# Four graph layers on eight cores: first layer's key and query rows in one bank, biases as products of TensorE, direct attention products for two graphs

### What is the reference?

```python
# x: (32, 256, 128), adj: (32, 256, 256) of 0 and 1
x = layernorm(x + gat8(x, adj))     # layer 0: 8 heads, leaky_relu(q_i + k_j + mask), softmax, heads @ fp_w + fp_b + x, sigmoid
x = layernorm(x + gin(x, adj))      # layer 1: relu(((1 + eps) x + adj x) W1 + b1) W2 + b2
x = layernorm(x + gin_rms(x, adj))  # layer 2: silu(rmsnorm((eps x + adj x) W1 + b1) * w) W2 + b2
x = layernorm(x + gat4(x, adj))     # layer 3: 4 heads of 32, leaky_relu(e_i + e_j), masked softmax
```

### What was edited?

Layer 0 computes the rows of all four graphs in one bank: graph g's eight queries and keys lie at rows 8g of each block of 32, through a shifted window of `Wqk`. The largest key, the offsets, the logits, the exponentials, the split and the turned keys of layer 0 are then made once for all graphs instead of four times. All four `xT` are loaded ahead of `fpw`. The biases of layers 1 and 2 are split into bf16 parts once and added by a product of TensorE into the bank of `project1` and `project2`; the eight additions `bias1` and `bias2` go, and the root mean square factor moves from `tanh2` and `residual2` to `gate`. Graphs 2 and 3 compute `attend3` with the attention weights as the stationary side, 33 columns for each product, straight to the output's layout, without `out3_T` and `turn_out3`. Ten products of zeros instead of nine stand at the head, `norm` gets a buffer for each graph, and `ORDER` is new for every engine: of the single steps, `norm/T` of graph 3 goes from ScalarE to VectorE, `norm/D` of graph 3 from VectorE to ScalarE, and `limits` of graph 0 from VectorE to GpSimd.

```diff
-DIRECT = ()
+DIRECT = (2, 3)
-QROWS = 2 * QUAD + H0
+QROWS = {0: KROW, 3: 2 * QUAD + H3}
...
-HEAD_FILLERS = 9
+HEAD_FILLERS = 10
...
-                    load_turned(0)
+                    for g in range(B):
+                        load_turned(g)
                     sp.dma_start(fpw_sb[:, :], fpw_in).then_inc(sig.fpw_loaded, 16)
-                    load_turned(1)
                     load_neighbours(0)
-                    for g in range(2, B):
-                        load_turned(g)
...
+                def rows0(_):
+                    out_bank = claim(0, "rows0")
+                    pe.wait_ge(sig.qk_ready, 1)
+                    for g in range(B):
                         pe.wait_ge(sig.xT_loaded[g], 16)
+                        first = H0 * (B - 1 - g)
+                        mm = pe.matmul(out_bank[:, 0:N], Wqk[:, first:first + P], xT[g][:, :], start=g == 0, stop=g == B - 1)
+                    mm.then_inc(sig.rows_done[0], 1)
...
+                def add_bias(out_bank, name):
+                    pe.wait_ge(sig.bias_ready, 1)
+                    pe.matmul(out_bank[:, 0:N], ones_rows[:, :], bias_parts(name).unsqueeze(1).broadcast_to([P, NB, P]),
+                              start=True, stop=False)
+
                 def project1(g):
                     out_bank = claim(g, "project1")
+                    add_bias(out_bank, "b12")
...
                 def project2(g):
                     out_bank = claim(g, "project2")
+                    add_bias(out_bank, "b22")
...
+                def attend3_direct(g):
+                    out_bank = claim(g, "attend3")
+                    pe.wait_ge(sig.V3_ready, g + 1)
+                    pe.matmul(out_bank[:, 0:NB * H3 * (D3 + 1)], zeros[:, 0:P], zeros[:, 0:NB * H3 * (D3 + 1)],
+                              start=True, stop=False)
+                    tiles = [tile for c in range(H3 // PAIR) for tile in parts(g, 3, c)]
+                    for h, m in tiles:
+                        pe.wait_ge(sig.weight_ready[3], part_count("vector", "weights", 3, g, h, m))
+                        for n in range(NB):
+                            k = (n * H3 + h) * (D3 + 1)
+                            mm = pe.matmul(out_bank[:, k:k + D3 + 1], Wt3[g % 2][:, m, h, n * P:(n + 1) * P],
+                                           V3[g % 2][:, m, h, 0:D3 + 1], start=False,
+                                           stop=(h, m) == tiles[-1] and n == NB - 1)
+                    mm.then_inc(sig.out3_done, 1)
...
                 def tanhs(g, b):
-                    act.wait_ge(sig.half_done, g + 1)
                     act.wait_ge(sig.gate_done[b], g + 1)
-                    nc.scalar.activation(tanh2[g % 2][:, b, :], gate[g % 2][:, b, :], ACT.Tanh,
-                                         scale=half_rms[g % 2][:, b:b + 1]).then_inc(sig.tanh_done[b], 1)
+                    nc.scalar.activation(tanh2[g % 2][:, b, :], gate[g % 2][:, b, :],
+                                         ACT.Tanh).then_inc(sig.tanh_done[b], 1)
...
                 def gates(g, b):
-                    dve.wait_ge(sig.sumsq_done[b], g + 1)
+                    dve.wait_ge(sig.half_done, g + 1)
...
-                    nc.vector.tensor_tensor(gate[g % 2][:, b, :], bank(g, "hidden2", b)[:, :], RMSW,
-                                            ALU.mult).then_inc(sig.gate_done[b], 1)
+                    nc.vector.scalar_tensor_tensor(
+                        out=gate[g % 2][:, b, :], in0=bank(g, "hidden2", b)[:, :], scalar=half_rms[g % 2][:, b:b + 1],
+                        in1=RMSW, op0=ALU.mult, op1=ALU.mult).then_inc(sig.gate_done[b], 1)
...
-                    for b in range(NB):
-                        last = nc.vector.scalar_tensor_tensor(
-                            out=y["D"][p][:, b, :], in0=bank(g, "project2")[:, b * P:(b + 1) * P],
-                            scalar=half_rms[p][:, b:b + 1], in1=x2b[p][:, b, :], op0=ALU.mult, op1=ALU.add)
-                    last.then_inc(sig.y["D"], 1)
+                    nc.vector.tensor_tensor(y["D"][g % 2][:, :, :],
+                                            bank(g, "project2")[:, 0:N].rearrange("p (b e) -> p b e", b=NB),
+                                            x2[g][:, :, :], ALU.add).then_inc(sig.y["D"], 1)
...
-                def bias_rest(g):
...
+                def bias_split(g):
+                    two_parts, low = biases[0:QUAD + 1, :], biases[0:1, :]
                     pool.wait_ge(sig.rows_loaded, 16)
+                    nc.gpsimd.tensor_tensor(two_parts, two_parts, upper_half(two_parts),
+                                            ALU.subtract).then_inc(sig.bias_rest, 1)
+                    pool.wait_ge(sig.bias_rest, 1)
+                    nc.gpsimd.tensor_tensor(low, low, upper_half(low), ALU.subtract).then_inc(sig.bias_ready, 1)
```

More of the change, by code:

```diff
@@ L49 @@
 ROWS = dict(fpb=P, b12=P, b22=P, b21=HID2, rmsw=HID2)
+BIASES = 2 * P + HID2
 ORDER = dict(
@@ L55 @@
     tensor="""
[L56 to L70, removed]
@@ L71 @@
-        3:spread3/0 2:attend3 3:values3 2:turn_out3 3:attend3 3:turn_out3""",
-    scalar="""
[L73 to L84, removed]
@@ L85 @@
-    vector="""
[L86 to L98, removed]
@@ new lines @@
+        0:fold_qk 0:rows0 0:fold_values/0 0:offsets0 0:fold_values/1 0:fold_qk3 0:values/1 0:turn_K0 0:fold_bias
+        0:spread0/1 0:spread0/0 0:values/2 0:spread0/2 0:values/0 0:values/3 1:values/1 0:spread0/3 1:values/3
+        0:attend/0 0:attend/1 1:values/0 1:spread0/0 0:attend/2 0:attend/3 1:spread0/2 1:spread0/1 2:values/1
+        0:attend/5 1:spread0/3 2:values/0 1:values/2 0:attend/4 2:values/2 2:spread0/3 1:attend/0 2:spread0/1
+        1:attend/1 1:attend/3 2:spread0/0 1:attend/2 1:attend/5 1:attend/4 3:spread0/2 3:values/1 3:values/3
@@ new lines @@
+        0:aggregate1 2:values/3 3:values/0 2:spread0/2 0:hidden1 3:values/2 3:spread0/3 3:spread0/1 2:attend/1
+        2:attend/0 0:project1 2:attend/2 1:aggregate1 2:attend/3 3:spread0/0 2:attend/4 2:attend/5 0:aggregate2
+        1:hidden1 0:hidden2/1 0:hidden2/0 1:project1 3:attend/0 3:attend/1 3:attend/3 3:attend/5 3:attend/4 3:attend/2
+        1:aggregate2 2:aggregate1 1:hidden2/1 2:hidden1 1:hidden2/0 0:turn_silu/0 2:project1 0:turn_silu/1 0:project2
+        3:aggregate1 2:aggregate2 3:hidden1 1:turn_silu/1 2:hidden2/0 3:project1 1:turn_silu/0 0:turn_x3 2:hidden2/1
@@ new lines @@
+        0:rows3 1:project2 3:aggregate2 0:offsets3 0:values3 3:hidden2/1 3:hidden2/0 0:turn_K3 1:turn_x3 2:turn_silu/0
+        2:turn_silu/1 1:rows3 2:project2 0:spread3/0 0:spread3/1 1:offsets3 3:turn_silu/0 3:turn_silu/1 1:turn_K3
+        3:project2 1:values3 1:spread3/1 2:turn_x3 2:rows3 0:attend3 2:offsets3 3:turn_x3 1:spread3/0 2:values3
+        0:turn_out3 3:rows3 2:turn_K3 3:offsets3 2:spread3/1 1:attend3 3:turn_K3 2:spread3/0 3:values3 1:turn_out3
+        3:spread3/1 3:spread3/0 2:attend3 3:attend3""",
@@ new lines @@
+    scalar="""
+        0:value_weights/0 0:exponentials0 0:value_weights/1 0:factors0 0:values/1 0:edges0/1 0:edges0/0 0:values/0
+        0:values/2 0:edges0/2 0:values/3 1:values/1 0:edges0/3 1:values/3 1:values/0 1:edges0/0 1:edges0/2 1:edges0/1
+        1:values/2 2:values/1 1:edges0/3 0:tanh0 2:values/0 2:edges0/1 2:values/2 2:edges0/3 2:edges0/0 0:norm/T
+        3:edges0/2 0:sum1 1:tanh0 3:values/1 3:values/3 2:edges0/2 2:values/3 3:values/0 0:relu1 3:edges0/3 1:norm/T
+        3:values/2 3:edges0/1 1:sum1 3:edges0/0 0:sum2 2:tanh0 1:relu1 0:squares/0 0:squares/1 2:norm/T 0:tanh2/0
+        1:sum2 0:tanh2/1 2:sum1 1:squares/1 3:tanh0 2:relu1 1:squares/0 0:silu_T/0 0:silu_T/1 1:tanh2/1 3:sum1
+        1:tanh2/0 2:sum2 3:relu1 2:squares/0 1:silu_T/1 1:silu_T/0 0:x3_T 2:squares/1 3:sum2 2:tanh2/0 0:values3
+        2:tanh2/1 0:exponentials3 3:squares/1 3:squares/0 1:x3_T 2:silu_T/0 2:silu_T/1 0:factors3 3:tanh2/1 3:tanh2/0
+        0:edges3/1 3:silu_T/0 3:silu_T/1 1:exponentials3 1:factors3 0:edges3/0 2:x3_T 1:edges3/1 1:values3 3:norm/D
+        0:out3_T 3:x3_T 2:exponentials3 1:edges3/0 2:factors3 2:values3 2:edges3/1 3:exponentials3 1:out3_T 2:edges3/0
+        3:factors3 3:values3 3:edges3/0 3:edges3/1""",
@@ new lines @@
+    vector="""
+        0:qk_weights 0:bias_terms/0 0:bias_terms/1 0:kmax0 0:bias_terms/2 0:logits0 0:bias_terms/3 0:qk3_weights
+        0:weights0/1 0:bias0 0:weights0/0 1:limits 0:weights0/2 0:head_sum/0 0:weights0/3 0:head_sum/1 1:weights0/0
+        1:weights0/1 0:head_sum/2 1:weights0/2 0:moments/T 1:weights0/3 1:head_sum/0 1:head_sum/1 1:head_sum/2
+        2:weights0/0 2:weights0/1 1:residual0 2:weights0/3 1:moments/T 2:weights0/2 3:weights0/2 0:residual1
+        0:moments/C 2:head_sum/0 0:norm/C 2:head_sum/1 2:head_sum/2 3:weights0/0 3:weights0/1 1:residual1 3:weights0/3
+        0:gate/0 1:moments/C 2:moments/T 0:gate/1 1:norm/C 3:head_sum/0 3:head_sum/1 3:head_sum/2 0:silu/0 0:silu/1
+        3:moments/T 2:residual1 2:moments/C 1:gate/1 3:norm/T 2:norm/C 1:gate/0 1:silu/1 0:residual2 1:silu/0
```

(151 more changed lines are left out.)

102 lines of the change are left out of this document (23 added, 79 removed).

### What does the profiler show before the change?

The page is one execution under the profiler, slowest core; times in us unless marked ns, Lnnn a source line. Parts: engine busy times, 40 slices in busy tenths (PEclk is TensorE's granted clock), DMA queues, the critical chain, the costliest instruction groups (busy, mean ns, idle before and its releaser), DMA issues.

```text
span 131.4 us, 2714 instructions; the slowest of 8 cores (130.4 to 131.4 us)
## 1 busy us (share of the span) xinstructions
PE 119.2 (91%) x794; PEld 90.9 (69%) x794; DVE 116.5 (89%) x387; ACT 91.3 (70%) x223; POOL 54.2 (41%) x95
## 2 busy tenths in 40 slices
PE   6969999999999999999999999999999998976710
PEld 2568664896599759988799879778498555554400
DVE  6716799999999999999999989779799999999981
ACT  4002599999999799696822766674899984798500
POOL 2000564029119640883065358734623525372350
PEclk9999999999999999999999999999999999999985
DMA  4899982000000000000000000000000000001012
GB/s 113 213 261 238 295 283 64 0 0 2 5 0 0 0 2 5 0 0 2 0 5 0 0 0 2 7 0 0 0 0 0 5 0 0 0 0 40 7 40 80
DMA packets 4574, 5.49 MB, mean 42 GB/s; under 512 B 336, under 2 KB 3920, under 8 KB 4560
## 3 DMA queue, kind: packets, MB, share of 16 engines
q1 hardware_dynamic: 4560, 5.32, 14.2%
HBM read 4.79 MB, written 0.52 MB: 40 GB/s over the span
## 4 chain that ended last, share of the span: by engine, by line
PE 69%; DVE 11%; DMA 6%; ACT 4%; issue 4%; POOL 3%; SPq 1%; POOLq 1%; DVEq 0%; ACTq 0%
PE bank L540 22%; PE bank L527 11%; PE bank L552 6%; DMA fpw_sb<-fpw 6%; PE bank L579 5%; PE bank L510 4%; PE bank L624 3%; DVE Wt L962 3%; PE bank L596 3%; PE bank L570 3%; PE bank L561 3%; DVE x L1014 2%; PE bank L488 2%; PE bank L458 2%; POOL row_R L1161 1%
## 5 line engine op out<-in xcount | busy, mean ns | idle before, releaser
L727 ACT ACTIVATE Wt<-bank,minus_E,E 128x256 f32<-128x256 f32 x96 | 45.7, 571 | 0.6 <-PE bank L510 0.4
L962 DVE SCALAR_TENSOR_TENSOR Wt<-Wt,E,limit 128x256 f32<-128x256 f32 x96 | 41.8, 499 | 0.2 <-ACT Wt L727 0.2
L540 PEld LDWEIGHTS bank<-G,Wt 128*128 128x128 f32 x256 | 30.1, 192 | 2.0 <-issue 1.3
L540 PE MATMUL bank<-G,Wt 128*128 128x129 f32 x256 | 30.9, 275 | 0.0
L527 PE MATMUL bank<-Wp,xT 128*128 128x512 f32 x32 | 15.9, 605 | 0.0
L984 DVE SCALAR_TENSOR_TENSOR zsum<-bank,rden,zsum 128x128 f32<-128x128 f32 x56 | 15.5, 343 | 0.3
L1161 POOL TENSOR_TENSOR row_R<-row_R 40x256 f32<-40x256 f32 (+1 forms) x6 | 4.5, 755 | 19.3 <-ACT row_R L699 19.1
L683 ACT COPY G<-bank 128x512 f32<-128x512 f32 x16 | 9.2, 604 | 1.0 <-PE bank L527 1.0
L624 PE MATMUL bank<-Wt,V 128*64 128x256 f32 x64 | 9.6, 390 | 0.2 <-DVE Wt L962 0.2
L510 PE MATMUL bank<-row_R,select 72*128 72x256 bf16 x48 | 8.9, 277 | 0.8 <-POOL row_R L1164 0.8
L596 PEld LDWEIGHTS bank<-late_sb,silT 128*128 128x128 f32 x64 | 7.8, 191 | 1.0 <-issue 0.8
(11 more groups left out here) (145 smaller groups left out, 243.0 us busy)
## 6 DMA issues: line engine op xcount, KB each, us to landing
adjT<-adjT SPq DMA_DIRECT2D x4, 256.0 KB, 10.0
late_sb<-late SPq DMA_DIRECT2D x1, 833.0 KB, 12.2
rows_sb<-row_pack SPq DMA_DIRECT2D x1, 704.0 KB, 10.4
xT<-xT SPq DMA_DIRECT2D x4, 128.0 KB, 7.3
fpw_sb<-fpw SPq DMA_DIRECT2D x1, 512.0 KB, 7.3
x_in<-x SPq DMA_DIRECT2D x4, 128.0 KB, 11.1
out<-x SPq DMA_DIRECT2D x4, 128.0 KB, 2.0
fold_sb<-fold SPq DMA_DIRECT2D x1, 320.0 KB, 4.9
```

What stands on the lines that cost most here:

```text
L540: mm = pe.matmul(out_bank[:, k:k + GV], Wt[p][:, m, h, n * P:(n + 1) * P], G[p][:, m, h, :], start=m == 0, stop=m == NB - 1)
L727: nc.scalar.activation(weight_buffer[s][p][:, m, h, :], bank(g, f"spread{s}", c)[:, k * N:(k + 1) * N], ACT.Relu, scale=E[s][p][:, m, h:h ...
L962: nc.vector.scalar_tensor_tensor(out=w, in0=w, scalar=E2[s][p][:, m, h:h + 1], in1=limit[g][:, m, :], op0=ALU.add, op1=ALU.min).then_inc(s ...
```

### How long did it take before?

| | |
|---|---|
| median of 3 runs | 133.16 us (133.12 to 133.18) |
| profiled execution | 133.2 us; span of its slowest core 131.4 us |
| spans of the eight cores | 130.4 to 131.4 us, mean granted clock 0.981 to 0.992 |
| PE busy | 119.2 us (91%) |
| DVE busy | 116.5 us (89%) |
| ACT busy | 91.3 us (70%) |
| POOL busy | 54.2 us (41%) |

### Did it help?

The edit cost 1.6% of the run time.

The changed kernel takes 135.12 us (134.87 to 135.85, 4 runs) against 133.14 us before: the ratio is 1.016, with a 95% interval of 1.012 to 1.020. It is slower by 1.6%, where 1.8% faster was forecast.

The account below looks back on a forecast made before the run. TensorE was taken to bound about 10 to 100 us, VectorE close behind, then VectorE's weights and the last graphs' short chains. Sum: 133.2 - 0.8 (TensorE) + 0.5 (`fpw`) - 1.2 (VectorE) - 1.0 (tail) = 130.7 us, range 128.9 to 132.8.

Parts of the forecast that it names:

- The tail: Last two graphs, third layer: direct products (2 to 3.5 us a graph) replace products, copy and transposes (about 3.8 us); gain 1.0 us.
- the strongest way to the other side: Late `fpw` costs the full 1.5 us, gate's wait stalls layer three, direct products slow at falling clock: about 134.2 us.
- Slower by any cause: Whole kernel: the chance given to a time slower by over 0.2%, 0.12.
- Direct products priced by their full weight loads: Third layer, last two graphs: 32 records with full weight loads, estimated at 2 to 3.5 us for a graph.
- The head: TensorE, head and middle: loses offset products and turned keys (1.7 us), gains eight bias products (0.9 us); 0.8 us saved.
- the late `fpw`: Head: `fpw` stands behind 384 KB more, about 1.5 us; rows of all graphs fill the gap, so 0.5 us charged.
- VectorE's 4.5 us less: VectorE loses logits, maxima and bias additions, near 4.5 us; frees TensorE's waits and its own path past 100 us; 1.2 us gain.
- Head and middle: The stretch before the tail: TensorE's 0.8 us gain, 0.5 us loss by late `fpw`, VectorE's 1.2 us gain.

### Why was the prediction wrong?

The main cause of the measured outcome is TensorE's clock from 117 us on. The direct products of graphs 2 and 3 move 33 columns for each weight load of 128 columns. In a row of 64 records of them the granted clock fell from 2.4 to 1.2 GHz, in the slowest core 1.7 us after the first, while TensorE issued without a pause, and the two graphs took 5.0 and 6.7 us. With 64 columns in place of 33, and only the output's places in the bank changed with it, the clock stayed full, the same records took 3.5 and 3.7 us, and the kernel took 131.65 us instead of 135.12 us. With the 33 columns kept and products of zeros put between, the clock stayed full too, and the kernel took 132.69 us.

The kernel before took 133.17 us beside these. All of the change but the direct products took 132.33 us, 0.84 less; with the direct form at full clock (64 columns) 131.65 us, another 0.68 less; with the clock fallen 135.12 us, 3.47 more (measured apart, where the kernel before took 133.14 us). These are the steps of one subtraction over four measured times, so they sum to the whole by construction.

The Trainium skill's page "TensorE: Matmul & The Clock Gate", in the section "What's actually happening", says that the clock's two levels follow how busy the array has been recently. This trace agrees on the two levels, 1.00 and 0.50; but TensorE was busy for 6.00 of 6 us at the lower one, and for 3.00 of 3 us at the upper one with 64 columns, so the busy share of its instructions does not tell the clock.

- **The tail: 2 to 3.5 us for a graph's direct products, a gain of 1.0 us.** This is the step that failed: the products took 5.0 and 6.7 us, and the form lost 2.8 us (132.33 to 135.12 us). At full clock it was sized rightly: 0.103 us a record is 3.3 us a graph, and with the clock held the form gains 0.68 us. The forecast priced the records at full clock alone and did not ask whether a stream of so few columns keeps it. It named a falling clock only as the strongest way to the other side, at 134.2 us, beside a late `fpw` (the weights of layer 0's output, a transfer moved back in the queue) that would delay the first attention; that delay did not come. Slower by any cause had a chance of 0.12.
- **Direct products priced by their full weight loads and not by their few columns.** Right at full clock: with the same load of 128 columns, 33 and 64 moved columns both take 0.10 to 0.115 us a record. The Trainium skill's page "TensorE: Matmul & The Clock Gate", section "Back-to-back issue gap", says that in a stream of loads and products both set the spacing; the trace agrees in that the spacing hardly followed the columns moved.
- **The head: 0.8 us gained on TensorE, 0.5 us lost by the late `fpw`.** `fpw` landed at 11.41 us instead of 9.42 us, 2.0 us later where 1.5 us was estimated, and still the first attention started 1.95 us earlier. The net gain was forecast at 0.3 us. By the two traces, the products for the rows of all graphs, 1.7 us before, now run before `fpw` lands instead of behind it; one set of offset products stands behind it instead of four (0.6 us instead of 1.5 us); and value products of 5.3 us instead of 6.5 us come ahead of the first attention. No run tried these alone.
- **VectorE's 4.5 us less: 1.2 us of gain.** Not seen. Its busy time fell by 8.2 us, but the lead of 1.95 us at the first attention did not grow: it was 2.0 us at the copy of layer 1's aggregate of graph 0 (45.1 against 47.1 us), 1.4 us at that of graph 3 (80.2 against 81.6 us), and 2.0 us at the last spread. Between 30 and 95 us TensorE was busy for 64.7 of 65 us (before: 65.0), so there was no wait there for a freed VectorE to shorten. Head and middle together were 1.5 us in the forecast; the traces show a lead of 2.0 us, and the kernel without the direct products gained 0.84 us of time.
- **Where the rest of that lead went.** Partly open. Over the executions of the kernel without the direct products the slowest core's span has a median of 130.3 us, against 131.4 us before, so 1.1 us of the lead is left at the end of the span. Another 0.25 us is lost outside it: the time exceeds the slowest core's span by 1.8 us with the old order and by about 2.05 us in every kernel with the new one, for a reason no trace shows. Single executions lose more. The new order leaves TensorE a wait of 1.1 us for `tanh` near 96 us (before: 0.4 us), and it is busy for 3.91 of the 5 us from 95 to 100 us in every core, against 4.64 to 4.97 us before. In one traced execution each of the kernels without the direct form, with 64 columns and with zeros between the direct products, one core then ran the next 5 us at a granted clock of 0.66 to 0.69 and ended 1.2 to 1.7 us behind the next slowest. Those executions were 1.3 to 1.6 us above their kernels' medians, so this explains slow single executions and not the medians. That the wait causes the loss was not tried by filling it.

### What carries over to other kernels?

Before making the large operand stationary and moving a few columns past it, price the form at half clock as well as at full: here a record was 0.103 or 0.20 us by that alone. If a product takes no longer with more columns, as here from 33 to 64, moving more may hold the clock at next to no cost; zeros in the unused columns were enough here. A form that is harmless for one graph (a ratio of 0.985 to the kernel before) can lose for two in a row (1.016), so look at how long the thin stream lasts, and at the granted clock of the stretch, not at TensorE's busy share, which read 100% in it.
